# A graph network on one core: layers written out with swapped banks and GpSimd subtractions, the deep block in pairs of heads

## The chip, the core and the metric

One core of one Trainium2 chip runs the whole program in one launch. The time is device microseconds of one execution. The kernel before has a median of 269.06 us in 3 runs (267.11 to 269.57).

## The reference, cut to what matters

128 nodes with 768 features, 2176 directed edges sorted by destination (self-loops included), 256 features per edge. Four blocks follow each other, and each is added to x and normalised:

```python
for l in range(3):                                   # block 1: three message layers
    msgs = nodes[src] + nodes[dst] + edge_proj
    agg = segment_sum(msgs, dst)
    h = relu(layernorm(concat(nodes, agg) @ W1[l].T + b1[l]) * ln_g[l] + ln_b[l])
    nodes = h @ W2[l].T + b2[l] + nodes
x = layernorm(x + nodes + attention(nodes))          # 8 heads of 96, Wqkv, Wo
x = layernorm(x + gat12(x))                          # block 2: 12 heads of 64, leaky-relu edge softmax
h = relu(gat1(x, W1)); x = layernorm(x + gat1(h, W2))  # block 3: two single-head convolutions
h = relu(layernorm(gat4(x)) * g1 + be1) + (x @ Wr1 + br1)  # block 4, "deep": 4 heads of 256
h = layernorm(gat(h)) * g2 + be2 + (h @ Wr2 + br2)   # one head of 768
x = layernorm(x + h)
```

A graph softmax is computed dense: logits of 128x128 per head, with -1e30 where no edge is, and the sums weighted by the count of equal edges.

## The kernel before, in words

**Engines and order.** Each engine has its own instruction stream, written out by hand in the order of the blocks; semaphores tie the streams. There is no planner: the order in the text is the order of execution on each engine. TensorE (PE) multiplies, VectorE (DVE) and ScalarE (ACT) share casts, normalisations and softmaxes, GpSimd (POOL) only sets memory and computes the deviations' reciprocals (L379), SyncE (SP) issues the weight loads.

**Weights.** The weights are cut in 70 units of 128x1536 f32 that SP loads in order into an 18-place ring. A product in three parts replaces an f32 product: ACT casts a unit to its high part (`high_part` L908 in the layers, `late_high` L973 after), DVE subtracts that from the unit to get its low part, written over half of the ring (`low_part` L1143, `late_low` L1341), and PE adds high x high (L595), high x low weights (L597) and low x high (L602), per chunk of 128 features and half of 384 outputs. A place of the ring is loaded again once the products that read it are done (`layer_read`, on the signals `hidden_proj` and `update_proj`, which the bias row L412 at a half's end raises).

**Setup.** PE counts edges with one-hot products, sums edge features by node (L504 to L520), multiplies `blka` into the twelve-head vectors `wlr` (L547), and projects the edge sums (L583). POOL then clears and fills w_l and w_r, the 128x1536 operands of the twelve heads' logits (L382 to L393). Six steps on DVE make the edge term (L1188).

**A layer** (a loop over the last two on PE, over all three on ACT and DVE). `fronts`: nodes are transposed (L562) into T and mixed with the adjacency (L566) into the banks G. `layer`: the hidden products go into A[0] and A[1], the aggregate's edge term is added on DVE out of G; each hidden half ends with its row b1. DVE takes the statistics, POOL the reciprocal deviation, DVE the shift mrs (L1252) and the norm of half a (L1204, two chunk groups), ACT that of half b (L947). PE fills the wait with ten warming products (`keep_warm`, W_NORM), transposes the norm (L630) into T; ACT takes relu with gain and bias from `lncol` for half a (L954), DVE for half b (L1261 to L1271). The update products go into A[2] and A[3], the low ones of each half behind the high ones of the same half; each ends with its row b2, and DVE adds the bank to the nodes (L1279). In DVE's order the low parts of units 8, 0 and 1 of the next layer stand behind the relu, of unit 2 behind the aggregate.

**Attention** is mostly DVE: low parts of q, k, v, Wo, softmaxes of eight heads, and dot products of the later convolutions' weights with their attention vectors (`weigh`, L1308).

**Twelve heads.** Raw logits of three groups of four are copied by ACT, DVE takes leaky-relu (L1207) and maxima, ACT the exponentials, DVE sums and scales; then PE transposes all groups (L725 to L749), ACT copies them, PE multiplies all heads (L754), DVE adds relu of it to x (L1424). The first deep unit's low part (`late_low(U_G1)`, L1420) stands between alpha and the sum.

**Deep block.** Products of g1 in two halves of 512 (L467 to L471), residual products in eight chunks of 128 (`residual`, L832), logits of all four heads together (`logits`), one softmax over four heads (`attention`), transposes (L785), aggregation per half (L847), statistics (L1514), norm, its transposes (L854), then the products of g2 and the second residual. The softmax of g2 has two whole-unit low parts inside (L1341); after it x gets the second residual (`add_residual`, L1545), statistics (L1550) and last norm.

## Time and profile before

| | us | share of span |
|---|---|---|
| profiled execution | 268.47 | |
| its span on the core | 266.6 | |
| PE busy | 243.8 | 91% |
| PE weight loads (beside PE) | 189.2 | 71% |
| DVE busy | 212.2 | 80% |
| ACT busy | 121.9 | 46% |
| POOL busy | 16.2 | 6% |
| DMA: 58.50 MB, mean 219 GB/s, best of 40 slices 420 GB/s | | |

The mean granted clock of PE is 0.993 of full. Time outside the span is start and end of the execution. Busy shares say how full an engine is over the whole; a stage ends with the chain of waits, which names the engine and line that came last at each step. In the timeline, a number in brackets is the time that the engine stood idle before the line, and what released it; an operation in PE's or DVE's rows can overlap the next by its start-up.

### The profile page before, as it was taken

Reading aid. Unit: us, or ns where it says so; the run is one execution under the profiler, and the core shown is the slowest. Engines: PE = TensorE matmul, PEld = TensorE weight load, DVE = VectorE, ACT = ScalarE, POOL = GpSimd, SP = SyncE. Lnnn points to the kernel's source line nnn. Section 1 sums busy time; section 2 is a strip of 40 time slices with the busy share of each in tenths; the row PEclk is TensorE's granted clock in tenths of the full one; section 3 lists DMA queues with packets and bytes.
Section 4 is the critical chain, followed back from the end, with each engine's and each line's share of the span. In section 5 each row is a group of like instructions: output and inputs, shape, how many; then the busy total and the mean of one; then the engine's idle time right before and its main releaser. Section 6 shows DMA issues by size and latency. Waiting matters only on the chain.

```text
span 266.6 us, 3823 instructions
## 1 busy us (share of the span) xinstructions
PE 243.8 (91%) x1339; PEld 189.2 (71%) x1339; DVE 212.2 (80%) x449; ACT 121.9 (46%) x174; POOL 16.2 (6%) x32
## 2 busy tenths in 40 slices
PE   8898989999999999999997999999999999779970
PEld 4485969589958995895794959566664688669850
DVE  0776999698969896999998888978654348889965
ACT  3063587538754875427383113941331236448100
POOL 4002900000000000000000000000000000000000
PEclk9999999999999999999999999999999999999997
DMA  7999997865696669999919662026062019000001
GB/s 269 397 349 341 349 391 281 346 216 230 226 371 230 236 236 353 413 420 396 417 47 413 262 236 120 0 76 261 9 236 111 0 17 420 37 2 0 0 1 59
DMA packets 12571, 58.50 MB, mean 219 GB/s; under 512 B 2630, under 2 KB 3078, under 8 KB 12422
## 3 DMA queue, kind: packets, MB, share of 16 engines
q1 hardware_dynamic: 12556, 58.30, 57.1%
q8 instruction: 9, 0.15, 0.2%
q14 instruction: 6, 0.05, 0.0%
HBM read 57.82 MB, written 0.47 MB: 219 GB/s over the span
## 4 chain that ended last, share of the span: by engine, by line
PE 40%; DVE 33%; ACT 8%; issue 7%; DMA 6%; SPq 2%; POOL 2%; DVEq 1%; POOLq 0%; ACTq 0%
PE bank L430 6%; DVE lows L1143 5%; DVE highs L1341 5%; PE bank L602 5%; PE bank L595 5%; DVE nodes L1308 4%; PE bank L597 4%; DMA blka<-in_blka 4%; ACT lows L973 3%; DMA region<-in_rows 2%; PE bank L471 2%; POOL rstd L379 2%; DVE norm L1204 1%; PE bank L467 1%; PE bank L469 1%
## 5 line engine op out<-in xcount | busy, mean ns | idle before, releaser
L1143 DVE TENSOR_TENSOR lows<-ring,highs 128x1536 fp32r<-128x1536 f32 x30 | 52.1, 1772 | 0.4
L908 ACT CAST highs<-ring 128x1536 fp32r<-128x1536 f32 x30 | 42.5, 1485 | 7.5 <-DMA ring<-in_stream 7.5
L595 PE MATMUL bank<-highs,act_parts 128*128 128x384 f32 x108 | 38.1, 353 | 2.1 <-ACT act_parts L954 0.8
L597 PE MATMUL bank<-lows,act_parts 128*128 128x384 f32 x108 | 36.3, 336 | 0.0
L403 PE MATMUL bank<-warm 128*128 128x512 bf16 x115 | 29.8, 399 | 1.3 <-POOL warm L360 1.3
L430 PE MATMUL bank<-ring,actT 128*128 128x384 f32 x72 | 24.9, 495 | 0.7 <-DMA ring<-in_stream 0.7
L595 PEld LDWEIGHTS bank<-highs,act_parts 128*128 128x128 f32 x108 | 20.3, 188 | 5.6 <-issue 2.1
L973 ACT CAST lows<-ring 128x1536 fp32r<-128x1536 f32 x14 | 20.3, 1490 | 7.7 <-PE bank L471 5.1
L430 PEld LDWEIGHTS bank<-ring,actT 128*128 128x128 f32 x72 | 13.5, 194 | 10.1 <-DMA ring<-in_stream 1.3
L602 PE MATMUL bank<-highs,act_parts 128*128 128x384 f32 x108 | 20.7, 336 | 0.0
L597 PEld LDWEIGHTS bank<-lows,act_parts 128*128 128x128 f32 x108 | 20.3, 188 | 0.0
L403 PEld LDWEIGHTS bank<-warm 128*128 128x128 bf16 x115 | 10.9, 102 | 12.8 <-issue 2.5
L467 PE MATMUL bank<-lows,act_parts 128*128 128x384 f32 x56 | 19.6, 350 | 0.1
L602 PEld LDWEIGHTS bank<-highs,act_parts 128*128 128x128 f32 x108 | 18.8, 188 | 0.1
L379 POOL TENSOR_TENSOR rstd<-veps,mhalf 128x1 f32<-128x1 f32 x9 | 5.0, 552 | 224.7 <-DVE veps L1196 157.0
L1341 DVE TENSOR_TENSOR highs<-ring,lows 128x1536 fp32r<-128x1536 f32 x10 | 17.3, 1754 | 1.1 <-ACT lows L973 1.1
L469 PE MATMUL bank<-lows,act_parts 128*128 128x384 f32 (+1 forms) x40 | 14.1, 353 | 0.0
L469 PE MATMUL bank<-highs,act_parts 128*128 128x384 f32 x40 | 13.4, 336 | 0.0
L1036 ACT COPY h_nat<-bank 128x384 f32<-128x384 f32 (+1 forms) x8 | 4.1, 512 | 18.2 <-PE bank L430 10.5
L1308 DVE CUSTOM_DVE_ANT_0 nodes<-ring,pair 128x384 f32<-128x384 f32 x24 | 11.9, 554 | 0.1
L1308 DVE CUSTOM_DVE_ANT_0 nodes<-ring,att_c 128x384 f32<-128x384 f32 x24 | 11.8, 554 | 0.0
L832 PEld LDWEIGHTS bank<-actT,ring 128*128 128x128 f32 x96 | 11.2, 192 | 0.6 <-issue 0.5
(228 smaller groups left out, 434.6 us busy)
## 6 DMA issues: line engine op xcount, KB each, us to landing
ring<-in_stream SPq DMA_DIRECT2D x65, 768.0 KB, 7.0
ring<-in_edge SPq DMA_DIRECT2D x2, 768.0 KB, 10.9
region<-in_att SPq DMA_DIRECT2D x1, 1024.0 KB, 4.6
att_c<-in_att SPq DMA_DIRECT2D x1, 768.0 KB, 13.7
pair<-in_att SPq DMA_DIRECT2D x1, 768.0 KB, 8.8
region<-in_att SPq DMA_DIRECT2D x1, 768.0 KB, 6.4
ring<-in_edge SPq DMA_DIRECT2D x1, 640.0 KB, 12.4
x<-in_x SPq DMA_DIRECT2D x1, 384.0 KB, 3.1
```

Of the source, the lines that this page charges most:

```text
L403: pe.matmul(bank_[:, :], warm[:, 0:P], warm[:, :], start=True, stop=True)
L430: mm = pe.matmul(bank_[:, 0:w], lhsT[:, k, :], ring[:, o:o + w], start=(k == 0), stop=(stop and k == chunks - 1))
L467: pe.matmul(bank_[:, 0:w], high[:, k, :], rounded(wh, w), start=(k == 0 and not after_rows), stop=False)
L469: mm = pe.matmul(bank_[:, 0:w], high[:, k, :], rounded(wl, w), start=False, stop=False)
L595: pe.matmul(bank_[:, 0:HALF], high, highs_r[:, b:b + HALF], start=(k == 0), stop=False)
L597: pe.matmul(bank_[:, 0:HALF], high, lows_r[:, b:b + HALF], start=False, stop=False)
L602: pe.matmul(bank_[:, 0:HALF], low, highs_r[:, b:b + HALF], start=False, stop=False)
L908: act.copy(highs_r[:, u], ring[:, u]).then_inc(sem("weight_high"), 1)
L973: act.copy(rounded(high_place(u), UNIT), ring[:, place(u):place(u) + UNIT]).then_inc(sem("late_high"), 1)
L1143: v.tensor_tensor(lows_r[:, u], ring[:, u], highs_r[:, u].bitcast(F32), ALU.subtract).then_inc(sem("weight_low"), 1)
L1308: v.tensor_tensor_reduce(junk_of_two(), ring[:, at:at + HALF], att[name][:, i * D + half * HALF:i * D + (half + 1) * HALF], 1.0, 0.0, ALU. ...
L1341: v.tensor_tensor(rounded(place(u), UNIT), ring[:, place(u):place(u) + UNIT], rounded(high_place(u), UNIT).bitcast(F32), ALU.subtract).the ...
```

## The change

**Layers.** The loops on PE, ACT, DVE and SP are written out. The banks of the hidden products and of the aggregate swap from layer to layer (`hidden_banks`, `spare_banks`), and the rows b1 and b2 are put into the banks ahead of the products, in place of as many warming products. SP's reloads wait for the high products of a half (`hidden_read`, `update_read`), not for the whole half. POOL takes the low part of unit 8 of each layer and of unit 2 of the next (`subtract_high`); the order of DVE's other low parts changes with it (`layer_low` gives each unit's signal). DVE takes the whole norm in three steps, ACT the whole relu, each transposed chunk by itself (`chunk_bank`), and from the second layer on ACT casts three units of the next layer ahead of it. The low update products of both halves stand behind all high ones.

**Setup.** blka and cols are loaded earlier, edge projections and rows stand ahead of the first fronts; w_l and w_r are filled by ACT at the end of attention. The masks are made in one step each.

**Twelve heads.** The three groups are interleaved on all engines; ACT scales eight of the twelve heads.

**Deep block and tail.** Logits, softmax, transposes and aggregation go by pairs of heads, residual chunks between; chunk 7 behind the norm's transposes. POOL takes two low parts of g2. In the tail the low parts go by half units behind the softmax of g2 (`tail_low`), the products that need them last (`tail_products`); half 0 of x is added on PE by a product with the identity.

```diff
+def layer_low(l, j):
+    if j == REGION - 1:
+        return "pool_low", 2 * l + 1
+    if j == 2 and l > 0:
+        return "pool_low", 2 * l
+    order = [0, 1, 2] if l == 0 else [0, 1]
+    order += [3, 4, 5, 6, 7]
+    return "weight_low", (7 * l + 1 if l else 0) + order.index(j) + 1
+POOL_LOWS = [U_G2 + 2, U_G2 + 3]
+TAIL_LOWS = [(U_R2 + 2, 0), (U_R2 + 2, UNIT // 2), (U_R2 + 3, 0), (U_R2 + 3, UNIT // 2)]
...
+        hidden_banks = [A[0:2] if l % 2 == 0 else G for l in range(LAYERS)]
+        spare_banks = [G if l % 2 == 0 else A[0:2] for l in range(LAYERS)]
+        chunk_bank = [[s[0][:, HALF:HALF + P], s[1][:, HALF:HALF + P], T[0][:, 0:P], T[0][:, P:2 * P],
+                       T[1][:, 0:P], T[1][:, P:2 * P]] for s in spare_banks]
...
-            for i in range(EDGE_PARTS):
+            load_edges(0)
+            sp.dma_start(blka[:, :], blka_in).then_inc(sem("blka_in"), 16)
+            sp.dma_start(cols[:, :], cols_in).then_inc(sem("cols_in"), 16)
...
+                sp.wait_ge(sem("hidden_read" if j < 6 else "update_read"),
...
-            with sp.Fori(0, LAYERS - 1) as l:
+            for l in range(LAYERS - 1):
...
+            sp.wait_ge(sem("hidden_proj"), 2 * LAYERS)
...
+            sp.wait_ge(sem("update_proj"), 2 * LAYERS)
...
-            pool.wait_ge(sem("edge_sums"), 1)
...
+            def subtract_high(l, j):
+                u = slice(j * UNIT, (j + 1) * UNIT)
+                pool.wait_ge(sem("weight_high"), REGION * l + (j + 1))
+                pool.tensor_tensor(lows_r[:, u], ring[:, u], highs_r[:, u].bitcast(F32), ALU.subtract
+                                   ).then_inc(sem("pool_low"), 1)
+            for l in range(LAYERS):
+                reciprocal_deviation(l)
+                subtract_high(l, REGION - 1)
+                pool.wait_ge(sem("hid_low"), 2 * (l + 1))
+                subtract_high(l + 1, 2)
+            for n in range(LAYERS, LAYERS + 4):
+                reciprocal_deviation(n)
+            for u in POOL_LOWS:
+                pool.wait_ge(sem("late_high"), LATE.index(u) + 1)
+                pool.tensor_tensor(rounded(place(u), UNIT), ring[:, place(u):place(u) + UNIT],
+                                   rounded(high_place(u), UNIT).bitcast(F32), ALU.subtract
+                                   ).then_inc(sem("pool_late_low"), 1)
+            for n in range(LAYERS + 4, LAYERS + 6):
...
+            pe.wait_ge(sem("edge_sum"), 1)
+            pe.transpose(G[1][:, 0:P], edge_sum[:, 0:P], ident[:, :])
+            pe.transpose(G[1][:, P:2 * P], edge_sum[:, P:2 * P], ident[:, :]).then_inc(sem("graph_T"), 1)
...
+            arrived(U_WE, U_WE)
+            edge_projection(range(HC))
+            keep_warm(T[0], W_ROWS)
+            pe.wait_ge(sem("rows_ready"), 32)
             for half in range(2):
-                pe.wait_ge(sem("rows_ready"), 32)
                 add_row(A[half], "bn", half * HALF, HALF).then_inc(sem("node_proj"), 1)
+            edge_projection(range(HC, KC))
...
+                        mm = pe.matmul(spare_banks[l][half][:, c * P:(c + 1) * P], nodes[:, cc * P:(cc + 1) * P],
+                                       mixT[:, :], start=True, stop=True)
...
+            def high_products(l, bank_, b0, xs):
...
-                              start=(k == 0), stop=False)
-                    pe.matmul(bank_[:, 0:HALF], high, lows_r[:, b:b + HALF],
...
+                              start=False, stop=True, skip_group_check=True)
+                    mm = pe.matmul(bank_[:, 0:HALF], high, lows_r[:, b:b + HALF],
+                                   start=False, stop=True, skip_group_check=True)
+                return mm
+            def low_products(bank_, b0, xs, ks):
+                for k in ks:
...
-                add_row(bank_, *bias).then_inc(sem(done), 1)
+                    mm = pe.matmul(bank_[:, 0:HALF], low, highs_r[:, b:b + HALF],
+                                   start=False, stop=True, skip_group_check=True)
+                return mm
...
+                    b0 = half * 2 * KC * HALF
+                    high_products(l, hidden_banks[l][half], b0, xs).then_inc(sem("hidden_read"), 1)
+                    low_products(hidden_banks[l][half], b0, xs, range(2 * KC)).then_inc(sem("hidden_proj"), 1)
+                first_rows(A[2:4], "b2", l * D, HALF, stop=True)
+                if l + 1 < LAYERS:
+                    first_rows(spare_banks[l], "b1", (l + 1) * D, HALF, stop=True)
+                keep_warm(T[0], W_NORM - (5 if l + 1 < LAYERS else 3))
...
+                    if c < 2 and l + 1 < LAYERS:
+                        mm = pe.matmul(chunk_bank[l][c], norm[:, c * P:(c + 1) * P], ident[:, :],
+                                       start=False, stop=True, skip_group_check=True)
+                    else:
+                        mm = pe.transpose(chunk_bank[l][c], norm[:, c * P:(c + 1) * P], ident[:, :])
+                    mm.then_inc(sem("hidT_psum"), 1)
...
+                    high_products(l, A[2 + half], (2 * 2 * KC + half * KC) * HALF, xs).then_inc(sem("update_read"), 1)
+                for part_ in range(2):
+                    for half in range(2):
+                        mm = low_products(A[2 + half], (2 * 2 * KC + half * KC) * HALF, xs,
+                                          range(part_ * HC, (part_ + 1) * HC))
+                        if part_ == 1:
+                            mm.then_inc(sem("update_proj"), 1)
+            first_rows(hidden_banks[0], "b1", 0, HALF, stop=True)
...
-            with pe.Fori(1, LAYERS) as l:
+            for l in range(1, LAYERS):
                 fronts(l)
...
+            pe.wait_ge(sem("ft"), 2)
+            head_transposes_back(0)
+            keep_warm(G[0], W_B1 // 2)
+            head_transposes_back(1)
+            aggregate_heads(0)
+            head_transposes_back(2)
+            aggregate_heads(1)
+            aggregate_heads(2)
...
+            def pair_logits(p):
...
+            def pair_transposes(p):
...
+            def pair_aggregate(p):
...
+            x_transposes(2)
+            late_products(U_G1, A[0], (act_high, act_low), KC, 0, 512, stop=True, ready=lambda which, k: pe.wait_ge(
+                sem("act_" + which), 2 * LAYERS + 3 + k // HC) if k % HC == 0 else None).then_inc(sem("g1_proj"), 1)
+            late_products(U_G1, A[1], (act_high, act_low), KC, 1, 512, ["high"])
+            pair_logits(0)
+            late_products(U_G1, A[1], (act_high, act_low), KC, 1, 512, ["low"], stop=True).then_inc(sem("g1_proj"), 1)
+            pe.wait_ge(sem("actT"), 10)
             residual(range(2))
-            logits(G[0], H3, "g1")
-            residual(range(2, 6))
+            pe.wait_ge(sem("conv_raw"), CONV["g1"] + 1)
+            pair_logits(1)
             first_rows(T, "g1b", 0, 512, stop=True)
...
-            residual([6, 7])
+            residual([2])
+            pair_transposes(0)
+            residual([3])
+            pair_aggregate(0)
+            pair_transposes(1)
+            residual([4])
+            pair_aggregate(1)
+            residual([5, 6])
...
+            residual([7])
...
+            pe.matmul(A[2][:, 0:HALF], ident[:, :], x[:, 0:HALF], start=False, stop=True).then_inc(sem("r2_proj"), 1)
             residual_rows(1)
-            second_residual(1, ["high"], range(4))
             first_rows(A[0:2], "g2b", 0, HALF)
...
+            tail_products("high", range(3))
...
-            second_residual(1, ["high", "low"], range(4, K3)).then_inc(sem("r2_proj"), 1)
+            tail_products("high", range(3, K3))
+            tail_products("low features")
+            tail_products("low weights").then_inc(sem("r2_proj"), 1)
...
+                early = 1 if l == 0 else 3
+                for j in range(early):
+                    high_part(l + 1, j)
+                for dst, done in ((hid_high, "hid_high"), (hidT, "hid_full")):
+                    for c in range(KC):
+                        act.wait_ge(sem("hidT_psum"), KC * l + (c + 1 if c < 2 else 4 if c < 4 else 6))
+                        act.activation(dst[:, c, :], chunk_bank[l][c], ACT.Relu,
+                                       bias=cols[:, COL_LNB + l * KC + c:COL_LNB + l * KC + c + 1],
+                                       scale=cols[:, COL_LNG + l * KC + c:COL_LNG + l * KC + c + 1]
...
+                for j in range(early, HC):
                     high_part(l + 1, j)
...
+            for i, w in enumerate((w_l, w_r)):
+                for q in range(2):
+                    s = slice(q * O1, (q + 1) * O1)
+                    act.copy(w[s, 1 - q:H1:2, :], warm[s, 0:P].unsqueeze(1).broadcast_to([O1, H1 // 2, P])
+                             ).then_inc(sem("w_lr"), 1)
...
+            def head_scales(b):
+                act.wait_ge(sem("b1_recip"), b + 1)
+                for h in range(4 * b, 4 * b + 4):
+                    ins = act.activation(e12[:, h, :], e12[:, h, :], ACT.Identity, scale=small[:, 32 + h:33 + h])
+                ins.then_inc(sem("b1_alpha"), 1)
...
+            copy_raw(0)
+            copy_raw(1)
+            head_exponentials(0)
+            copy_raw(2)
+            head_exponentials(1)
+            copy_ft(0)
+            copy_ft(1)
+            head_scales(0)
+            head_exponentials(2)
+            copy_alphas(0)
+            head_scales(1)
+            copy_alphas(1)
+            copy_alphas(2)
+            for u in range(U_G1, U_G1 + 3):
+                late_high(u)
...
             copy_h(A[0:2], 512, 0, "g1")
+            pair_raw(0)
             copy_h(A[0:2], 512, 1, "g1")
+            pair_exponentials(0)
             late_high(U_G2)
-            raw_logits(H3, "g1")
+            pair_raw(1)
+            copy_pair_alphaT(0)
+            pair_exponentials(1)
             late_high(U_G2 + 1)
-            exponentials(H3, "g1")
+            copy_pair_alphaT(1)
             late_high(U_G2 + 2)
-            copy_alphaT(H3, "g1")
             late_high(U_G2 + 3)
...
-            step(v.tensor_scalar(maskf[:, 0:P], cnt[:, :], 0.5, MASKED, ALU.is_lt, ALU.mult))
-            step(v.tensor_scalar(maskf[:, P:2 * P], cnt_self[:, :], 0.5, MASKED, ALU.is_lt, ALU.mult))
...
+            for m, edges in ((mask1, cnt), (mask2, cnt_self)):
+                v.tensor_scalar(m[:, :, :], edges[:, :].unsqueeze(1).broadcast_to([P, 4, P]), 0.5, MASKED,
+                                ALU.is_lt, ALU.mult).then_inc(sem("masks"), 1)
+            low_part(0, 0)
...
+            low_part(0, 1)
...
+                node_low(0)
+                add_edges(0)
+                if l > 0:
+                    low_part(l, 1)
+                add_edges(1)
+                node_low(1)
+                if l == 0:
+                    low_part(l, 2)
...
-                normalise(norm[:, 0:P], A[0][:, 0:P]).then_inc(sem("hidden_norm_a"), 1)
-                normalise(norm[:, P:HALF], A[0][:, P:HALF]).then_inc(sem("hidden_norm_a"), 1)
...
+                row_stats(l)
+                for a, b in ((0, P), (P, HALF), (HALF, D)):
+                    normalise(norm[:, a:b], hb[a // HALF][:, a % HALF:a % HALF + b - a]
+                              ).then_inc(sem("hidden_norm"), 1)
+                low_part(l + 1, 0)
...
-                    low_part(l + 1, half)
+                    v.wait_ge(sem("hid_full"), KC * l + HC * (half + 1))
+                    v.tensor_tensor(half_of(hid_low, half), half_of(hidT, half),
+                                    half_of(hid_high, half).bitcast(F32), ALU.subtract).then_inc(sem("hid_low"), 1)
...
-            low_part(LAYERS, 2)
...
-            late_low(U_G1)
...
+            head_maximum(0)
+            head_maximum(1)
+            head_sums(0)
+            head_maximum(2)
+            head_sums(1)
+            head_sums(2)
+            v.wait_ge(sem("b1_recip"), 3)
+            for h in range(8, H1):
+                ins = v.tensor_scalar(e12[:, h, :], e12[:, h, :], small[:, 32 + h:33 + h], None, ALU.mult)
+            ins.then_inc(sem("b1_last_alpha"), 1)
...
+            late_low(U_G1)
...
+            terms_of(H3, "g1", 512, [0])
+            pair_diagonals(0)
+            pair_maximum(0)
+            terms_of(H3, "g1", 512, [1])
+            pair_diagonals(1)
+            pair_alpha(0)
+            pair_maximum(1)
+            late_low(U_G2)
+            pair_alpha(1)
             for half in range(2):
                 v.wait_ge(sem("g1_agg"), half + 1)
                 step(v.bn_stats(stats[:, 6 * half:6 * half + 6], T[half][:, :]))
+                if half == 0:
+                    late_low(U_G2 + 1)
...
-            attention(1, "g2", True, in_logits=(U_R2 + 2,), in_exponentials=(U_R2 + 3,))
...
+            attention(1, "g2", True, under_logits=lambda: tail_low(U_R2 + 2, 0, UNIT // 2))
+            tail_low(U_R2 + 2, UNIT // 2, UNIT)
+            tail_low(U_R2 + 3, 0, UNIT // 2)
+            tail_low(U_R2 + 3, UNIT // 2, UNIT)
...
-                    add_residual(1)
...
+                step(v.scalar_tensor_tensor(x[:, s], norm[:, s], rstd[:, 0:1],
+                                            x[:, s] if half == 1 else A[2][:, 0:HALF], ALU.mult, ALU.add))
```

## Rows read from the trace of the kernel before

**Rows 1.** The page, busy line (section 1) and chain by engine (section 4), whole span
```profile
PE 243.8 (91%) x1339; PEld 189.2 (71%) x1339; DVE 212.2 (80%) x449; ACT 121.9 (46%) x174; POOL 16.2 (6%) x32
...
PE 40%; DVE 33%; ACT 8%; issue 7%; DMA 6%; SPq 2%; POOL 2%; DVEq 1%; POOLq 0%; ACTq 0%
```

**Rows 2.** By stretch: us, busy of PE, PEld, DVE, ACT, POOL, PEclk, DMA share, GB/s
```profile
60.80:87.80 27.00, 26.41 (x150) 22.37 (x148) 23.90 (x32) 17.27 (x22) 0.56 (x1) 1.00 0.72 264
...
114.10:157.60 43.50, 40.90 (x223) 31.96 (x220) 40.29 (x100) 16.83 (x23) 0.55 (x1) 1.00 0.76 306
...
208.40:237.90 29.50, 26.20 (x166) 21.80 (x166) 18.93 (x48) 12.28 (x22) 0.55 (x1) 1.00 0.28 107
...
256.10:266.60 10.50, 2.62 (x14) 2.12 (x12) 6.68 (x15) 0.00 (x0) 1.10 (x2) 0.82 0.11 38
```

**Rows 3.** Chain of waits, 58 to 90 us: start, us, engine, line, count
```profile
65.19 2.08 PE bank L602 x12
...
67.27 0.27 PE bank L412
...
67.54 0.37 PE bank L595
...
76.15 0.87 DVE norm L1204 x2
...
78.69 1.06 ACT hidT L954 x3
```

**Rows 4.** Timeline of DVE, the tail: start, us, engine, line, operation, tiles, [idle before]
```profile
251.60 1.75 DVE L1341 TENSOR_TENSOR highs<-ring,lows 128x1536 fp32r<-128x1536 f32 x1
...
256.10 0.57 DVE L1550 BATCH_NORM_STATS2 stats<-bank 128x6 f32<-128x384 f32 x1 [1.36 <-PE bank L889]
```

**Rows 5.** Timeline of PE, POOL and DVE, setup and first layer
```profile
23.76 0.40 PE L547 MATMUL bank<-blka 64*128 64x24 f32 x2 [1.25 <-DMA blka<-in_blka]
...
27.84 1.65 POOL L390 COPY region<-wlr 64x768 f32<-64x768 f32 x1
...
28.73 2.38 DVE L1143 TENSOR_TENSOR lows<-ring,highs 128x1536 fp32r<-128x1536 f32 x1
...
32.75 0.83 POOL L390 COPY region<-wlr 64x768 f32<-64x768 f32 x1
...
36.31 0.44 PE L595 MATMUL bank<-highs,act_parts 128*128 128x384 f32 x1 [0.62 <-DVE lows L1143]
```

**Rows 6.** Timeline of ACT, PE and DVE, second and third layer
```profile
72.44 1.48 ACT L908 CAST highs<-ring 128x1536 fp32r<-128x1536 f32 x1 [2.00 <-DMA ring<-in_stream]
...
78.12 0.44 PE L595 MATMUL bank<-highs,act_parts 128*128 128x384 f32 x1 [0.30 <-ACT act_parts L954]
...
87.77 0.42 PE L595 MATMUL bank<-highs,act_parts 128*128 128x384 f32 x1
...
103.12 0.85 DVE L1204 TENSOR_SCALAR norm<-bank,mv,rstd 128x128 f32<-128x128 f32 x2
```

**Rows 7.** Timeline of DVE and ACT, start and end of attention
```profile
116.57 0.95 DVE L1328 TENSOR_TENSOR x<-x,nodes 128x768 f32<-128x768 f32 x1
...
158.24 0.87 ACT L900 COPY actT<-bank 128x384 f32<-128x384 f32 x2 [9.31 <-PE bank L713]
```

**Rows 8.** Timeline of DVE, end of the twelve-head block
```profile
177.38 0.56 DVE L1424 SCALAR_TENSOR_TENSOR x<-bank,x 128x384 f32<-128x384 f32 x1 [0.26 <-PE bank L754]
```

**Rows 9.** Timeline of PE, deep block
```profile
228.68 0.66 PE L785 MATMUL bank<-ident,region 128*128 128x128 f32 x4 [0.67 <-DVE region L1468]
...
236.42 1.37 PE L854 MATMUL bank<-ident,norm 128*128 128x128 f32 x8 [1.74 <-DVE norm L1204]
...
237.88 0.45 PE L467 MATMUL bank<-lows,act_parts 128*128 128x384 f32 x1
```

**Rows 10.** Chain of waits, 205 us to the end, deep block
```profile
218.08 2.68 PE bank L832 x24
...
233.77 0.71 DVE stats L1514
```

354 lines of the change are left out of this document (165 added, 189 removed).

## The prediction

> **What bounds the kernel now.** I read the busy line and the chain first: PE is busy for 91% of the span, DVE for 80%, and the chain is 40% PE and 33% DVE [rows 1], so no engine bounds the whole. Then the same by stage [rows 2]: a layer has PE at 26.4 of 27.0 us, though that counts ten warming products and matmuls that wait for each other's inputs; attention has DVE at 40.3 of 43.5; the first part of the deep block has PE at 26.2 of 29.5; the last 10.5 us hold 2.6 us of PE. So each edit is priced at the wait that ends last in its own stage, from the timeline there. TensorE has a granted clock of 1.00 (2.4 GHz) in these stretches but the last, so no edit is credited with clock.
>
> **Unit prices.** A 128x384 product costs 2.08/12 = 0.174 us [rows 3]. A bias row between products costs 0.27, and the product behind it takes 0.37 instead of 0.17, 0.45 together; where a DVE read waits for the row it is 0.3 [rows 3]. A subtraction of one unit (128x1536) is 1.75 on DVE, 1.7 from start to start [rows 4]. An activation of 128x128 is 1.06/3 = 0.35 [rows 3].
>
> **What POOL's subtractions cost (the change's one new operation).** The trace has no such operation on POOL; the nearest are its copies of 64x768. Left alone one takes 0.83; beside DVE's subtraction one takes 1.65, and the DVE subtraction that starts under it takes 2.38 instead of 1.75 [rows 5]. The times fit the two taking turns: the copy stands until DVE's first subtraction ends at 28.73, runs 0.8, and only then DVE's second runs its 1.7. So I count that a POOL subtraction stops DVE operations with two SBUF inputs, and not those that read PSUM. Its length: twice the elements and two inputs make 4 x 0.83 = 3.3 us, called D below. Bounds: 1.7 (as if one input cost nothing) and 6.6 (4 x 1.65). I take 3.3, from the undisturbed copy.
>
> The Trainium skill, GPSIMD Engine Reference, section "Performance versus the Vector engine", has 4497 ns for a two-input add of 2048 elements, and its section on choosing an engine sends such work to VectorE; no run here shows a POOL subtraction yet. By that figure D is an estimated 3.4, and the sum would be about 0.3 us less.
>
> **Setup and layer 0: 1.5.** blka lands ahead of two feature loads instead of behind everything; PE waited 1.25 for it [rows 5]. The edge products end about 1.7 earlier, but the bias rows and edge projections now stand ahead of the first transposes, so the first hidden product gains only about 0.4. What counts is DVE: the third weight unit's low part let PE go on at 36.31 after a wait [rows 5]. DVE now does two node copies 0.9, six edge terms 1.9, unit 1's low part 1.7, two node and two aggregate steps 2.0, unit 2's 1.7, from about 27.5: ready at 35.7, 0.6 sooner; gone are POOL's copies beside it and the gain columns. Bias rows leave both hidden halves: 0.45 + 0.3. The shift mrs, one small DVE step ahead of the norm, leaves: 0.1.
>
> **A layer: 2.0 for each of the two later periods.** Call N the first normalisation (76.15) and H the first hidden product (87.77): N to H is 11.6, H to the next N 15.4 [rows 3, 6]. After: ACT takes each transposed chunk by itself, so the first update product starts at N+1.15 instead of N+1.97 (78.12 [rows 6]); six high parts at 0.35 keep pace with two products each; both halves' high products end at N+5.4. DVE normalises until N+1.2, then its next subtraction stands behind POOL until N+D, ends N+5.0, and the low part of the hidden values is ready at N+5.5: PE meets it within 0.1. Twelve low products end at N+7.7, the two node sums at N+7.9 and 8.4, the fronts give H = N+9.9. Gain 1.7. H to N: two rows less (0.75), but unit 1's low part now sits behind the aggregate step on DVE and keeps PE 0.3, and ACT's casts and DVE's six subtractions end at the same 13.3 as PE's products: gain 0.3. The warming products lose five of ten to four rows at no cost: PE waits there anyway.
>
> **Out of the layers: 1.1.** DVE's chain through attention started with the sum into x at 116.57, 13.45 after N (103.12) [rows 6, 7]. After: POOL's second subtraction ends N+9.6, DVE's for the query's second unit N+11.3, two low copies N+12.3: 1.1 sooner. Attention stays DVE's own chain, unchanged: 0. Its loads move with it, since SP now waits for the high products instead of whole halves. ACT's eight fills of w_l and w_r (64x768, about 0.8 each, 6.4) go into ACT's idle 9.31 [rows 7]; without that cover they would delay the next block by what exceeds it.
>
> **Twelve-head block: 1.6.** Eight of DVE's twelve head scalings go to ACT, the raw logits and exponentials interleave, and the head products run between transposes. Written out in the engines' order, the last product ends at 175.6, with ACT (exponential, scale, copy) as the last to wait for; DVE's sum, which waited for PE until 177.38 [rows 8], starts 1.6 sooner. A late subtraction moves behind the norm, into a wait of DVE for PE's terms: 0.
>
> **Deep block: 3.2.** PE waited 0.67 before the alpha transposes and 1.74 before the norm's, with another wait at the aggregation between [rows 9]. In pairs, the second head pair's sums reach the bank at 229.4 and DVE's second statistics start there instead of 233.77 [rows 10]: the norm comes 4.4 sooner, at 231.2. But residual chunk 7 (2.68/2 = 1.34 [rows 10]) now follows the transposes, so the deep products start at 234.65 instead of 237.88 [rows 9]. From there PE runs 48 products as before. POOL's two units end at 234.6 and 238.0 (231.2 + 2D) against needs at 237.4 and 238.9: hidden, with 0.9 to spare.
>
> **Tail: 1.2.** The whole-unit subtraction of 1.75 between maximum and sums leaves, one before it shrinks to half [rows 4]: alpha comes 1.7 sooner. Then PE is late: rows, the product that adds x and g2b end 1.2 before the old transposes; three half subtractions (2.6) end on DVE as the statistics come due. The statistics of 256.10 [rows 4] start 0.9 sooner and lose the wait between them: 1.2. The tail products' 21 x 0.174 end just before x needs them.
>
> **Sum:** 1.5 + 4.0 + 1.1 + 1.6 + 3.2 + 1.2 = 12.6 us. Several of these have two engines meeting within 0.2 us, so I hold back 1.0. From the profiled execution's 268.47 (span 266.6 and 1.9 around it) this leaves 256.9; the median shown is 0.6 above that execution. Forecast **257.0**.
>
> **Rivals.**
> (a) *ACT's early casts come late* (0.15). Before the second and third norm ACT now has three casts of the next layer's units in front of the relu. The first such unit made ACT wait 2.00 until 72.44 [rows 6], 4.9 after its release; at 1.9 us a unit (786 KB at the page's best slice, 420 GB/s) the third is cast 1.2 before the relu is due, but at the layer's mean of 264 GB/s [rows 2] (3.0 a unit) it is 1.0 late, twice: about 259 to 260.
> (b) *Half of it stays* (0.15): the pairs or the interleaved heads meet waits that I don't see, or D is near 4.2, where every layer and the exit lose 1.3 of their gain: 261 to 265.
> (c) *POOL bounds it* (0.05). A subtraction of D delays the hidden low part by D - 3.3 and the next layer's second unit by about D - 3.8, three times, and the deep block by 2D - 7.65: 8D - 29 in all. It eats the sum at D = 5.2; at 5.6 the kernel takes about 272, at the bound of 6.6 about 280. For it: the copy beside DVE took 1.65; against: 0.83 undisturbed, and the new ones are placed beside PSUM reads.
> The Trainium skill's rule on choosing an engine, cited above, is what speaks for it.
> (d) *The releases don't bite* (0.03): the stages end on the same loads as before; within 1% of 269. Against: the layers' DMA share is 0.72 and the deep block's 0.28 [rows 2].
>
> **Numbers.** The forecast, 254 to 259, has 0.62. The range 254 to 263 takes in (a), most of (b) and D between 3 and 4.3. A measurement of this kernel tells about 1% from no change: faster 0.92, within 0.03, slower 0.05.
>
> **What would show it.** Right: POOL subtractions near 3.3 with DVE's next one standing until they end; layer period near 25.0; first update product 1.2 after the norm; the two deep waits gone and PE without a break from 218 to the deep products; statistics pair at the end without a gap. Wrong: POOL above 4.2, ACT's relu late behind a cast that waits for DMA, PE waiting for pool_low, or the head block's products no earlier after its norm.

## The result, and the profile after

The changed kernel takes 256.82 us in the median of 10 executions (254.85 to 257.35), the kernel before 267.6 (266.23 to 269.57, 10 executions): ratio 0.957, 95% interval 0.953 to 0.961. The forecast was 257.0, and faster. The profiled execution of the changed kernel took 254.79 (span 253.0); the one that the sum started from took 268.47. Of the ten executions four took 254.85 to 255.03 and six 256.68 to 257.35, so the median lies in the second group and the profile in the first (experiment 7).

The busy line and the chain by engine, after, against [rows 1]:

```profile
PE 236.2 (93%) x1328; PEld 188.1 (74%) x1328; DVE 201.6 (80%) x419; ACT 135.7 (54%) x206; POOL 35.6 (14%) x34
PE 51%; DVE 31%; issue 8%; ACT 7%; POOL 2%; POOLq 0%; DVEq 0%
```

PE's share of the chain went from 40% to 51%: more of the kernel now ends on products. The same by stretch (columns as in [rows 2]). The first two run from the first normalisation N to the second and from the second to the third; then come attention, the twelve heads, the two convolutions, the first part of the deep block, and the last 10.5 us:

```profile
44.57:71.14 26.57, 24.66 (x144) 22.18 (x143) 22.83 (x25) 20.69 (x27) 7.46 (x4) 1.00 0.76 288
71.14:96.47 25.33, 24.75 (x145) 22.19 (x143) 21.60 (x25) 19.57 (x26) 7.46 (x4) 1.00 0.75 278
108.60:149.10 40.50, 38.46 (x209) 29.90 (x207) 37.57 (x96) 21.75 (x28) 0.55 (x1) 1.00 0.74 289
149.10:170.00 20.90, 18.92 (x141) 15.18 (x140) 15.96 (x64) 14.52 (x33) 0.55 (x1) 1.00 0.31 121
170.00:198.30 28.30, 27.86 (x120) 16.22 (x118) 18.98 (x48) 7.49 (x17) 0.55 (x1) 1.00 0.41 147
198.30:225.50 27.20, 26.60 (x171) 22.10 (x170) 17.89 (x54) 13.64 (x27) 4.12 (x3) 1.00 0.29 116
242.50:253.00 10.50, 4.17 (x23) 3.67 (x21) 6.69 (x16) 0.00 (x0) 1.10 (x2) 0.89 0.10 37
```

Each term of the sum, taken between the same two events of the two profiles:

| stretch | before | after | gain | forecast |
|---|---|---|---|---|
| start to first N | 49.16 | 44.57 | 4.6, of which 3.3 are the change's (below) | 1.5 |
| first to second N | 26.99 | 26.57 | 0.4 | 2.0 |
| second to third N | 26.97 | 25.33 | 1.6 | 2.0 |
| third N to the sum into x | 13.45 | 12.12 | 1.3 | 1.1 |
| sum into x to its norm (attention) | 40.55 | 40.54 | 0 | 0 |
| norm to norm, twelve heads | 22.50 | 20.87 | 1.6 | 1.6 |
| norm to norm, convolutions | 28.30 | 28.30 | 0 | 0 |
| norm to the first product of g2 | 29.96 | 27.01 | 3.0 | 3.2 |
| first product of g2 to the end | 28.72 | 27.69 | 1.0 | 1.2 |

Where the first N falls depends on the execution too. The two profiles differ before any changed instruction matters: the row vectors landed at 8.32 us and at 6.51. The setup was left as before in one kernel below (deep part alone), whose N falls at 48.52 with its first edge cast at 11.95; the changed setup has 45.17 with that cast at 12.26 (deep units on DVE). From this pair I take 3.3; the twelve profiled executions with the changed setup have their first N between 44.57 and 45.96, with 45.2 in the middle, which against the same 48.52 is 3.3 too (2.6 and 4.0 at the ends). With 3.3 the terms are 12.3 in all, and the other 1.3 of the 13.6 between the two spans is put down to such landings. No kernel takes back the setup's edits one by one.

### The profile page after: what moved, and what is told of

Read it like the earlier page. It is cut to its first block, busy times and chain, and to the rows that moved or that the text cites. A ratio compares the mean times of both kernels' runs of the same rounds, so it can differ in the third digit from the quotient of the medians.

```text
span 253.0 us, 3574 instructions
## 1 busy us (share of the span) xinstructions
PE 236.2 (93%) x1328; PEld 188.1 (74%) x1328; DVE 201.6 (80%) x419; ACT 135.7 (54%) x206; POOL 35.6 (14%) x34
## 4 chain that ended last, share of the span: by engine, by line
PE 51%; DVE 31%; issue 8%; ACT 7%; POOL 2%; POOLq 0%; DVEq 0%
PE bank L461 10%; DVE lows L1307 7%; DVE nodes L1454 5%; PE bank L631 4%; PE bank L633 4%; PE bank L643 4%; PE bank L434 3%; PE bank L891 3%; DVE highs L1486 3%; PE bank L499 3%; PE bank L501 3%; PE bank L503 2%; POOL rstd L404 2%; DVE norm L1365 2%; DVE lows L1486 1%
## 5 line engine op out<-in xcount | busy, mean ns | idle before, releaser
L1307 DVE TENSOR_TENSOR lows<-ring,highs 128x1536 fp32r<-128x1536 f32 x24 | 48.9, 2070 | 1.2 <-ACT highs L1015 1.1
L631 PE MATMUL bank<-highs,act_parts 128*128 128x384 f32 x108 | 37.1, 344 | 2.5 <-DVE lows L1307 2.5
L633 PE MATMUL bank<-lows,act_parts 128*128 128x384 f32 x108 | 36.3, 336 | 0.0
L434 PE MATMUL bank<-warm 128*128 128x512 bf16 x95 | 24.8, 396 | 1.3 <-POOL warm L385 1.3
L410 POOL TENSOR_TENSOR lows<-ring,highs 128x1536 fp32r<-128x1536 f32 x6 | 20.8, 3472 | 10.4 <-DVE act_parts L1425 5.5
L643 PE MATMUL bank<-highs,act_parts 128*128 128x384 f32 x108 | 20.2, 336 | 0.0
L434 PEld LDWEIGHTS bank<-warm 128*128 128x128 bf16 x95 | 8.9, 101 | 10.6 <-issue 2.7
L499 PE MATMUL bank<-lows,act_parts 128*128 128x384 f32 x48 | 16.5, 344 | 0.0
L1177 ACT COPY h_nat<-bank 128x384 f32<-128x384 f32 (+1 forms) x8 | 4.0, 506 | 16.4 <-PE bank L461 10.5
L1454 DVE CUSTOM_DVE_ANT_0 nodes<-ring,att_c 128x384 f32<-128x384 f32 x24 | 11.8, 555 | 0.0
L891 PE MATMUL bank<-actT,ring 128*128 128x128 f32 x96 | 11.8, 276 | 0.0
## 6 DMA issues: line engine op xcount, KB each, us to landing
att_c<-in_att SPq DMA_DIRECT2D x1, 768.0 KB, 15.1
```

What stands on the lines that cost most here:

```text
L410: pool.tensor_tensor(lows_r[:, u], ring[:, u], highs_r[:, u].bitcast(F32), ALU.subtract).then_inc(sem("pool_low"), 1)
L434: pe.matmul(bank_[:, :], warm[:, 0:P], warm[:, :], start=True, stop=True)
L499: pe.matmul(bank_[:, 0:w], high[:, k, :], rounded(wh, w), start=(k == 0 and not after_rows), stop=False)
L631: pe.matmul(bank_[:, 0:HALF], high, highs_r[:, b:b + HALF], start=False, stop=True, skip_group_check=True)
L633: mm = pe.matmul(bank_[:, 0:HALF], high, lows_r[:, b:b + HALF], start=False, stop=True, skip_group_check=True)
L643: mm = pe.matmul(bank_[:, 0:HALF], low, highs_r[:, b:b + HALF], start=False, stop=True, skip_group_check=True)
```

## The experiments

All times are medians; ratios are to the kernel before run beside them.

**1 and 2. The two halves alone.** "Layers only" is the changed kernel with the deep block and tail taken back to the kernel before; "deep only" puts just these into the kernel before. The core of the edit for layers only, as seen from the changed kernel (`...` stands for lines left out):

```diff
-POOL_LOWS = [U_G2 + 2, U_G2 + 3]
+POOL_LOWS = []
...
-            pair_logits(1)
-            residual([2])
-            pair_transposes(0)
+            logits(G[0], H3, "g1")
+            residual(range(2, 6))
+            alpha_transposes(G[1], H3, "g1")
```

> The changed kernel with its deep block and tail as before (logits and softmax of four heads at once, no GpSimd subtraction there, whole-unit low parts in the last softmax); setup, layers, exit and twelve heads as changed. Theory A (the parts add): the traces give 4.0 us of the gain to the deep block and 1.3 less 0.3 in the tail's own terms, some 4.0 us after the third normalisation of x, and 7.8 ahead of it; so this kernel keeps 7.8: 259.8 us, 0.971 of the kernel before. Rival B (the parts lean on each other, the deep loads starting earlier with the earlier layers): the result is off that by more than 1 us, above 261 or below 258.5.

> The kernel before with the deep block and tail as changed alone (pairs of heads, two GpSimd subtractions, half units behind the last softmax). Theory A: gains 4.0 us, 263.6, 0.985 of the kernel before; deep norm some 4.0 earlier behind the norm of x, deep products 2.7 earlier, end 4.0 earlier. Rival B: less than 3 or more than 5 us, because the deep block's loads are later in this order.

Layers only: 261.1, ratio 0.974 (0.969 to 0.978), 7.1 us of 268.27. Deep only: 264.99, 0.987 (0.980 to 0.995), 3.4 us. Together 10.5 where the whole change gives 11.6 by its ratio; the difference lies inside the intervals. By the medians alone this does not settle it: layers only kept 7.1 of the 7.8 expected, and its 261.1 is 0.1 past the bound at which its rival B begins (above 261). Its profiled execution took 259.33, near the 259.8 of theory A; the two executions at the median had mean clocks of 0.986 and 0.987, the profiled one 0.993. The traces decide it: from the norm of x to the norm in the deep block it is 27.64 before, 27.83 with the layers only, 23.59 with the deep part only, 23.67 with both, and behind the first N every other stretch of the table above is, in either half, within 0.4 us of the kernel that it was taken from. The parts add.

**3. The second layer's missing 1.6.** POOL's first two subtractions, the changed kernel:

```profile
44.50 3.47 POOL L410 TENSOR_TENSOR lows<-ring,highs 128x1536 fp32r<-128x1536 f32 x1
52.93 3.47 POOL L410 TENSOR_TENSOR lows<-ring,highs 128x1536 fp32r<-128x1536 f32 x1 [4.96 <-ACT highs L1015]
```

The second one waited for ACT's cast of unit 2. What DVE did meanwhile, in this layer and at the same place of the next:

```profile
55.03 2.98 DVE L1307 TENSOR_TENSOR lows<-ring,highs 128x1536 fp32r<-128x1536 f32 x1
57.94 0.55 DVE L1385 TENSOR_TENSOR pair<-bank,pair 128x384 f32<-128x384 f32 x1
...
81.60 1.75 DVE L1307 TENSOR_TENSOR lows<-ring,highs 128x1536 fp32r<-128x1536 f32 x1
83.27 0.55 DVE L1385 TENSOR_TENSOR pair<-bank,pair 128x384 f32<-128x384 f32 x1
```

DVE's subtraction took 2.98 where it takes 1.75, and the sum of the aggregate's second half stood behind it. The edit lets ACT cast one unit more ahead of the relu of layer 0:

```diff
-                early = 1 if l == 0 else 3
+                early = 2 if l == 0 else 3
```

> The changed kernel, but in the first layer ACT casts two units of the next layer ahead of the relu, not one. Theory A (the period of the second layer is 1.2 longer than the third's because GpSimd's subtraction of its unit 2 starts at 52.93, behind two casts that follow the relu, and DVE's unit 1 stands behind it for 1.23): the subtraction starts some 1.4 earlier, DVE's unit 1 takes 1.75 again, the period falls from 26.57 to 25.3, the whole to 1.2 less than the changed kernel (about 255.6, 0.953 of before). Rival B (the loads: unit 1 lands too late to be cast before the relu is due at 45.6): the relu starts later by the wait, the period stays within 0.3 of 26.6 or grows, the whole within 0.5 of the changed kernel.

254.59, ratio 0.951 (0.947 to 0.955). The subtraction on DVE is back to its length, and the second period is 25.34 (N at 45.96 and 71.30):

```profile
56.42 1.75 DVE L1307 TENSOR_TENSOR lows<-ring,highs 128x1536 fp32r<-128x1536 f32 x1
```

Theory A holds in the stage (1.23 gained). The medians, 254.59 here and 256.82 for the changed kernel, do not measure it: of these six executions one lies in the second group of experiment 7, of the changed kernel's ten six did, and the first N came 1.4 later in this profile. The cleaner pair is 7a and 7b below, which differ by this edit alone and ran beside each other: 256.2 and 254.84.

**4. POOL half as long again**, the forecast's rival (c) put to the test. Each of the eight subtractions is done in three halves: first half subtracted in place, second half subtracted, first half multiplied by ones. In short:

```diff
+                pool.tensor_tensor(ring[first], ring[first], highs[first], ALU.subtract)
+                pool.tensor_tensor(lows[second], ring[second], highs[second], ALU.subtract)
+                pool.tensor_tensor(lows[first], ring[first], onesf (broadcast), ALU.mult)
```

> The changed kernel with each of GpSimd's eight subtractions made half as long again (the first half of the unit is subtracted and then multiplied by ones), some 5.3 us in place of 3.47. Theory A (the prediction's rival c: DVE's next subtraction stands until GpSimd ends, and PE has no slack behind it): six times 1.5 to 2.0 in the layers and 2.9 in the deep block, 13.4 in all: about 270, slower than the kernel before. Theory B (GpSimd's length is mostly hidden): under 5 us lost, below 262. Between: only the first subtraction of each layer is exposed, +6, about 263.

269.32, ratio 1.006 (1.002 to 1.010): the gain is gone. A subtraction that runs beside PSUM reads now takes 5.1 (82.38 to 87.44, below), near the 5.2 at which rival (c) said that it would eat the sum. POOL and DVE, second layer:

```profile
75.02 1.81 POOL L412 TENSOR_TENSOR ring<-ring,highs 128x768 f32<-128x768 f32 x1
76.79 3.35 POOL L413 TENSOR_TENSOR lows<-ring,highs 128x768 fp32r<-128x768 f32 x1
80.11 1.78 POOL L416 TENSOR_TENSOR lows<-ring,onesf 128x768 fp32r<-128x768 f32 x1
82.38 1.83 POOL L412 TENSOR_TENSOR ring<-ring,highs 128x768 f32<-128x768 f32 x1 [0.49 <-DVE act_parts L1435]
84.17 1.84 POOL L413 TENSOR_TENSOR lows<-ring,highs 128x768 fp32r<-128x768 f32 x1
85.97 1.47 POOL L416 TENSOR_TENSOR lows<-ring,onesf 128x768 fp32r<-128x768 f32 x1
```
```profile
76.45 2.00 DVE L1317 TENSOR_TENSOR lows<-ring,highs 128x1536 fp32r<-128x1536 f32 x1
79.54 2.76 DVE L1435 TENSOR_TENSOR act_parts<-hidT,act_parts 128x384 fp32r<-128x384 f32 x2 [1.09 <-ACT hidT L1067]
```

Taking turns is plain here: DVE's subtraction, ready at 76.45, starts when POOL's first half ends (76.8) and ends at 78.45; POOL's next, issued at 76.79, takes 3.35, its own 1.7 behind DVE's 1.66. The periods grow to 29.25 and 27.69 (by 2.7 and 2.4), the way out by 2.7. PE waits 2.11 in each layer and 3.16 in the deep block:

```profile
82.03 0.41 PE L641 MATMUL bank<-highs,act_parts 128*128 128x384 f32 x1 [2.11 <-POOL lows L416]
243.48 0.44 PE L509 MATMUL bank<-lows,act_parts 128*128 128x384 f32 x1 [3.16 <-POOL highs L433]
```

The three stretches and the 3.16 make 11.0; the formula 8D - 29 gives 11.8 at D = 5.1. The totals are near, the path is another. The three stretches behind an N lost less than the 3.1 that the formula gives each, the deep block more than its 2.6. And in the layers PE waits for POOL's own low part of unit 8, not for the low part of the hidden values as in rival (c): three short operations let DVE in between, so the first subtraction of a layer takes 6.9 (75.02 to 81.89). One long operation of 5.1 was not run. The profiled execution lost a further 1.6 in attention and 1.4 behind the wait in the deep block, where PE's clock fell; it fell in the first layer too, at 53.51 (experiment 7).

**5. Which subtractions are worth their place on POOL.** Three kernels give one kind each back to DVE; the changed kernel ran beside them, unaltered.

```diff
-                subtract_high(l, REGION - 1)      # unit 8 on DVE
+                low_part(l, 8)
...
-                subtract_high(l + 1, 2)           # unit 2 on DVE
+                low_part(l, 2)
...
-POOL_LOWS = [U_G2 + 2, U_G2 + 3]                  # deep units on DVE
+            late_low(U_G2 + 2); late_low(U_G2 + 3)
```

> The changed kernel again, unaltered, so that the next three have it beside them on one chip. 0.957 of the kernel before. Its first normalisation should fall anywhere from 44.5 to 46.0 (where it fell in four kernels with this setup); if the first landings decide that, the casts of the edge features shift by as much, and the periods of the layers stay 26.57 and 25.33.

> The changed kernel, but VectorE takes unit 8's low part in every layer, right behind the norm, and GpSimd only unit 2's. Theory A (behind the norm DVE stands until GpSimd ends, 3.65 for a subtraction of 1.75, so handing unit 8 to GpSimd gains nothing): DVE's two subtractions end at N+4.8 where one ended at N+5.0, the periods stay 26.6 and 25.3 within 0.2, the whole within 0.5 us of the changed kernel. Rival B (GpSimd takes 1.7 off DVE's path a layer): each period 1.0 to 1.7 longer, the whole 3 to 5 us.

> The changed kernel, but VectorE takes unit 2's low part of every layer, behind the low part of the nodes, and GpSimd only unit 8's. Theory A (this subtraction runs where DVE reads PSUM or waits, so it does take work off DVE): the third layer's period 1.1 longer (DVE's unit 3 then starts behind it, 1.1 later), the second's unchanged (the block of 1.23 goes, the work of 1.7 comes back, both ahead of the same cast), the way out of the layers 0.9 longer: 2.0 us in all. Rival B (GpSimd gains nothing here either): within 0.5 us of the changed kernel.

> The changed kernel, but VectorE takes the two low parts of the deep block that GpSimd has, between the sums of the high features and those of the low ones. Theory A (DVE is on the path from 226 us to the end): twice 1.67, 3.3 us later at the end. Rival B (PE's 48 products set the path there): under 1 us.

Changed kernel: 256.29 (0.954; 0.949 to 0.960), first N at 45.74, periods 26.57 and 25.33. Unit 8 on DVE: 255.89 (0.953; 0.948 to 0.958), periods 26.77 and 25.33; rival B is out. The rows behind the norm, the changed kernel first, then with unit 8 on DVE:

```profile
72.50 3.65 DVE L1307 TENSOR_TENSOR lows<-ring,highs 128x1536 fp32r<-128x1536 f32 x1
76.08 1.13 DVE L1425 TENSOR_TENSOR act_parts<-hidT,act_parts 128x384 fp32r<-128x384 f32 x2
```
```profile
73.41 3.42 DVE L1311 TENSOR_TENSOR lows<-ring,highs 128x1536 fp32r<-128x1536 f32 x2
76.74 0.55 DVE L1430 TENSOR_TENSOR act_parts<-hidT,act_parts 128x384 fp32r<-128x384 f32 x1
```

One DVE subtraction that stands behind POOL takes 3.65; two of its own take 3.42. Three of POOL's eight subtractions therefore gain nothing. Unit 2 on DVE: 257.8 (0.958; 0.954 to 0.963), periods 26.72 and 26.73, way out 13.08, so 0.15 + 1.40 + 0.95 = 2.5 by the trace against 2.0 expected; by the medians it is 1.5. Deep units on DVE: 258.48 (0.962; 0.957 to 0.967), 2.2 us more than the changed kernel beside it; DVE's statistics come 23.07 behind the deep norm, not 20.53. That is 2.5 where 3.3 were expected. These five subtractions do pay, the second layer's least (0.15, as its cast comes late there): DVE reads PSUM or waits beside them.

**6. The twelve heads** as before, in the changed kernel (in short):

```diff
-            head_maximum(0)
-            head_maximum(1)
-            head_sums(0) ...        # and head_scales on ACT
+            for b in range(3): raw, maximum; for b in range(3): sums, all scales on DVE
```

> The changed kernel with the twelve-head block as before (raw logits, exponentials and scales in three passes, all scales on DVE, transposes ahead of all head products, the first deep unit's low part ahead of the sum into x). Theory A: norm to norm of x goes from 20.87 back to 22.5, the whole 1.6 us longer, 0.963 of before. Rival B (the block's gain was lent by its loads or by the late low part moved out of it): under 0.8 or over 2.4 us.

257.09 (0.961; 0.957 to 0.965); norm to norm 22.49 (149.34 to 171.83), 1.6 more than the changed kernel's 20.87, as forecast from the written-out order. The total does not measure this term: the changed kernel did not run beside it.

**7. Two groups of executions.** Of the changed kernel's executions some took 254.8 to 255.0 at a mean clock of 0.994 to 0.997, the others 256.7 to 257.4 at 0.987 or 0.988. The profiled execution with unit 2 on DVE happened to be of the second kind. Its stretches in attention, with the part at the lower level as the third row, and those of the changed kernel beside it (the seventh column is PE's clock):

```profile
137.00:142.00 5.00, 3.81 (x20) 2.83 (x20) 4.00 (x10) 2.32 (x4) 0.00 (x0) 0.82 1.02 423
142.00:147.00 5.00, 4.68 (x29) 4.44 (x29) 2.78 (x7) 2.10 (x4) 0.00 (x0) 0.84 0.85 352
140.16:143.57 3.41, 3.41 (x18) 3.41 (x17) 1.60 (x7) 0.58 (x1) 0.00 (x0) 0.50 1.01 419
```
```profile
134.80:139.80 5.00, 3.77 (x27) 2.79 (x27) 4.34 (x11) 2.32 (x4) 0.00 (x0) 1.00 1.02 422
139.80:144.80 5.00, 4.68 (x32) 4.44 (x31) 3.83 (x12) 3.62 (x6) 0.00 (x0) 1.00 0.92 379
```

The stretch from the sum into x to its norm took 42.12 in the first, 40.53 in the second. In both PE had just waited for ACT's probabilities, 1.98 and 1.81:

```profile
138.19 0.66 PE L744 MATMUL bank<-ident,region 128*128 128x128 f32 x4 [1.98 <-ACT region L1109]
```
```profile
136.03 0.66 PE L742 MATMUL bank<-ident,region 128*128 128x128 f32 x4 [1.81 <-ACT region L1107]
```

The length of this wait alone does not tell which kind it will be. In experiment 4 the same wait was 1.76, and the clock fell behind it (second fence, first row; the other row is the fall in its deep block):

```profile
143.86 0.66 PE L752 MATMUL bank<-ident,region 128*128 128x128 f32 x4 [1.76 <-ACT region L1117]
```
```profile
145.67:149.08 3.41, 3.41 (x17) 3.22 (x16) 1.56 (x7) 0.59 (x1) 0.00 (x0) 0.50 1.03 426
244.65:248.06 3.41, 3.41 (x12) 3.41 (x11) 2.06 (x2) 0.03 (x1) 0.00 (x0) 0.50 0.00 0
```

In the deep part alone it was 1.92, and the clock stayed at 1.00.

Three kernels fill that wait with warming products:

```diff
-W_PROB = 4                             # in the tuple of counts
+W_PROB = 8                             # 7a; 7b: with early = 2 as well
...
-                keep_warm(G[0], W_PROB)
+                keep_warm(G[0], 2 * W_PROB if b == 0 else W_PROB)   # 7c: W_PROB 4, early = 2
```

> The changed kernel with eight warming products, not four, ahead of each set of transposes in the softmax of the eight-head attention. Theory A (executions of the changed kernel fall in two groups 2.1 us apart, at mean clocks of 0.995 and 0.988, because after a wait of some 1.9 us of PE there TensorE's clock falls in some of them; one run with the fall shows 0.82 to 0.84 there and 1.6 us more): all executions at 0.993 or more, within 1 us of each other, the median up to 1 us below the changed kernel's (0.953 of before). Rival B (the fall has another cause): two groups as before. Rival C (the products stand in the way of the transposes): every execution 0.5 to 1 us longer.

> Both: two units cast ahead of the relu in the first layer, and eight warming products in the attention's softmax. If the first saves the 1.23 that the second layer's period showed and the second the slower group: 0.948 to 0.950 of before, second and third period 25.3, no execution over 1 us above the fastest. If the first was only luck of the first landings: 0.953.

> Two units cast ahead of the relu in the first layer, and eight warming products ahead of the first set of transposes only (ahead of the second set they cost 0.84 from the sum into x to its norm: 41.38 against 40.54). Theory A: all executions at 0.994 or more, norm to norm through attention 40.5, periods 25.3, 0.945 to 0.948 of before. Rival B (the second wait's four products also let the clock fall in some executions): two groups again, 0.950.

7a: 256.2 (0.956; 0.952 to 0.960), all executions from 255.78 to 256.89 at 0.992 to 0.996: no execution is of the second kind (theory A), and every execution pays (rival C too): attention took 41.38, because the second set of eight stands in front of transposes that did not wait. 7b: 254.84 (0.951; 0.948 to 0.955), just above the 0.948 to 0.950 expected. 7c, eight products in the first wait alone: **253.92 (0.949; 0.945 to 0.953)**, all executions from 253.65 to 254.29, attention 40.54, periods 25.34 and 25.32. It is the best kernel here, though a little short of what was expected of it (0.945 to 0.948, every mean clock at 0.994 or more: three of the six are at 0.992 or 0.993). The changed kernel itself did not run beside these three. In their profiles the wait is 0.92 or 0.93, and none of their 18 executions is of the second kind. In each of the eight other runs with the changed layers, experiment 4 apart, at least one in six is, by its time and mean clock.

## Why the forecast came out right, point by point

**The new operation.** D was 3.3 by the undisturbed copy; it measured 3.47 in the layers and 6.92 for the two of the deep block. The Trainium skill (GPSIMD Engine Reference, "Performance versus the Vector engine") leads to an estimated 3.4, and the trace agrees. The forecast's reading of [rows 5], that POOL and DVE operations with two SBUF inputs take turns and PSUM reads go on, held for every operation beside POOL's subtractions in the changed kernel's profile: DVE's operations that read a bank kept their length where they are seen both beside POOL and alone (0.55 for the sums), and those with two SBUF inputs stood (1.75 became 2.4 to 3.65). The Trainium skill's page SBUF — State Buffer, section "Who interferes with whom", has the same rule, an exclusive lock on a port pair that the two engines share. The Trainium skill's rule to keep two-input elementwise work on VectorE (GPSIMD Engine Reference, "Engine selection") is right here for unit 8's three subtractions; the other five pay on POOL (experiment 5).

**Setup and layer 0: 3.3, forecast 1.5.** The failed step is "from about 27.5". I put DVE's node copies 1.4 behind the 26.12 of the profile before, because edge projections now stand ahead on PE. But the edge sums before them end earlier, as blka no longer makes PE wait, and the projections and the warming products behind them run in the time in which the old setup's PE waited for blka and then for the bias rows to land. So the copies start at 25.59 where the old setup starts them at 25.48 (the pair above, old and new):

```profile
25.48 1.02 DVE L1239 COPY nodes<-bank 128x384 f32<-128x384 f32 x2 [3.54 <-PE bank L430]
```
```profile
25.59 1.02 DVE L1320 COPY nodes<-bank 128x384 f32<-128x384 f32 x2 [2.40 <-PE bank L443]
```

The chain of DVE behind them took 7.8 (8.2 forecast), and the rest to N gave 1.1 (0.85).

**The layers: 0.4 and 1.6, forecast 2.0 each.** Two steps failed. "The first update product starts at N+1.15": it starts at N+1.80, as the third of DVE's norms ends at N+1.45 and PE transposes all six chunks before it multiplies. DVE and PE, changed kernel:

```profile
71.14 1.45 DVE L1365 TENSOR_SCALAR norm<-bank,mv,rstd 128x128 f32<-128x128 f32 x3 [0.67 <-POOL rstd L404]
```
```profile
72.38 0.81 PE L680 MATMUL bank<-ident,norm 128*128 128x128 f32 x4
72.94 0.42 PE L631 MATMUL bank<-highs,act_parts 128*128 128x384 f32 x1
```

N to H is 10.39 (81.53), not 9.9; H to N 14.94, not 15.1. The other step is one that the forecast did not take: with rival (a) it asked whether three casts ahead of the relu are too many, and not what happens in the first layer, where only one stands ahead and the others follow the relu; that cost 1.23 (experiment 3). Rival (a) itself did not happen: in the second layer ACT waited 0.63 for the load of the last early cast, and its relu still began at N+0.99, as in the first (45.56):

```profile
70.69 1.47 ACT L1015 CAST highs<-ring 128x1536 fp32r<-128x1536 f32 x1 [0.63 <-DMA ring<-in_stream]
72.13 2.39 ACT L1057 ACTIVATE act_parts<-bank,cols 128x128 fp32r<-128x128 f32 x6
```

**Way out, attention, heads: 1.3, 0 and 1.6**, forecast 1.1, 0 and 1.6. The fills of w_l and w_r cost nothing.

**Deep block: 3.0, forecast 3.2.** The norm comes 3.97 sooner behind the norm of x, 4.4 were forecast. (In the forecast's lines 231.2 + 2D is 237.8 at D = 3.3, not 238.0; nothing hangs on it.) Of the two waits of PE in [rows 9] none is left; one of 0.32 is new, before the second pair's transposes (timeline of PE):

```profile
217.50 0.44 PE L909 MATMUL bank<-ident,region 128*128 128x128 f32 x2 [0.32 <-DVE region L1694]
217.77 1.50 PE L891 MATMUL bank<-actT,ring 128*128 128x128 f32 x12
```

**Tail: 1.0, forecast 1.2.** In the timeline of DVE the statistics run as a pair without a gap, but "the tail products end just before x needs them" failed by 0.35:

```profile
242.50 1.20 DVE L1750 BATCH_NORM_STATS2 stats<-bank 128x6 f32<-128x384 f32 x2
246.78 0.56 DVE L1763 TENSOR_TENSOR x<-bank,x 128x384 f32<-128x384 f32 x1 [0.35 <-PE bank L972]
```

So the total was right because a setup term that was 1.8 too small paid for layers that were 2.0 too large, and little of the 1.0 held back was needed (12.3 of 12.6). That the median came within 0.2 of 257.0 is luck in two more ways. The profiled execution is 2.1 below the 256.9 that the sum left for it, by the 1.0 held back and the 1.3 of landings, less the 0.3 that the terms fell short. And six of the ten executions are some 2.0 longer than that group, at a lower mean clock, where the forecast credited no edit with clock and charged none for it. The two offsets have nothing to do with each other; had the other group been the larger, the median would have been near 255.0.

## What to carry to other kernels

An operation given to POOL is worth what DVE does meanwhile: count DVE's own time beside it, and if DVE has nothing but two-input SBUF work there, keep it on DVE. When one iteration of a written-out loop has another order than the rest, give it its own line in the sum. Fill a wait of PE only where the products end before the awaited operand comes: 7a paid 0.84 in attention for products that did not, 7c nothing.

## What the runs showed of the hardware

- With one setup the row vectors landed at 6.67 us in one execution (deep only) and at 8.32 in another (the kernel before), and the first N fell at 48.52 and 49.16. In twelve profiled executions with the changed setup the first N falls between 44.57 and 45.96. The changed kernel itself has 44.57 in one and 45.74 in another; every stretch behind agrees within 0.02, and the spans are 253.0 and 254.2, so the shift stays to the end. Why the landings differ was not tried, and the rows' landing alone does not set N: unit 8 on DVE has it at 6.37 and N at 45.27.
- In two profiled executions PE's granted clock fell to its lower level (0.50, 1.2 GHz) for 3.41 us in attention, 2.0 and 1.8 us after the end of a wait of 1.98 and 1.76, and attention took 1.6 us more; after waits of 1.71 to 1.92 in other executions it stayed at 1.00. With the wait cut to 0.92 no execution of the longer kind was seen among 18, so the wait has a part in it; what decides beside it stays open. The kernel before ran at mean clocks of 0.977 to 0.993 beside the last kernel; which of its waits does that, no profile here shows.
